# A recommendation kernel: its first two steps reordered, its feature towers and inner rounds moved

## The chip, the cores and the metric

The kernel runs on one core of a Trainium2 chip. The metric is the device time of one execution in microseconds (us); the kernel before took 1450.85 us, the median of three runs (1450.5 to 1451.88). An engine is named as in the profile: PE (TensorE, matmuls; PEld its weight loads), DVE (VectorE), ACT (ScalarE), POOL (GpSimd), SP (SyncE, here only a queue of transfers). "SPq", "ACTq" and "POOLq" are transfers being issued from that engine's instruction stream.

## The reference, cut to what matters

B is 1024, F is 7 features, C is 256 values per example (32 from the dense features, 32 from each of 7 sparse ones).

```python
dense_out = jnp.maximum(dense_features @ dw1 + db1, 0.0) @ dw2 + db2
idx = jnp.argmax(sparse_features[:, :, None] == tokenizers[None, None, :], axis=2)
gathered = emb_tables[jnp.arange(F)[None, :], idx]               # (B, 7, 64)
h = jnp.maximum(jnp.einsum('bfe,feh->bfh', gathered, sw1) + sb1, 0.0)
sparse_out = jnp.einsum('bfh,fho->bfo', h, sw2) + sb2            # (B, 7, 32)
concat = jnp.concatenate([dense_out, sparse_out.reshape(B, -1)], axis=1)
flattened = jnp.einsum('bi,bj->bij', concat, concat).reshape(B, -1)
logits = jnp.maximum(flattened @ pw1 + pb1, 0.0) @ pw2 + pb2     # pw1: (65536, 512)
return jax.nn.sigmoid(logits).squeeze()
```

## The kernel before, in words

**The product.** The outer product of the 256 values with themselves is symmetric, so the rows (i, j) and (j, i) of pw1 are added first and each pair is multiplied once. The pairs are dealt into 129 *steps*, a step being two tiles of 128 pairs. Each tile needs the products of the values (`prod`, 128 x 1024) and the summed weights (`w_ij`, 128 x 512). Both are split into a rounded head and a tail (`x_head`, `x_tail`, `w_head`, `w_tail`), and PE forms three terms (head by head, weight tail by head, head by tail) for 4 groups of 128 hidden units and 2 halves of the batch: 3 terms x 2 tiles x 8 PSUM banks = 48 matmuls of 512 columns a step (`step_products`). The sums stay in the 8 banks over all steps.

**Who does what in a step.** SP loads the weights, four steps ahead (`load_weights`). DVE runs, for step s: `sum_weights(s)`, `weight_tails(s-1)`, `spread_lower(s)` (two shuffles that lay the lower value of each pair over the lanes), `product_tails(s-1)`, `multiply(s)`. ACT makes the heads (`split_weights`, `split_products`). Heads and tails have two buffers, so ACT's head of step s waits until PE is through with step s-2.

**Rounds.** `ROUNDS` lists the steps in groups with one set of value rows each; `load_rows` fetches them from `features_dram`, where the features are stored as they become known. An INNER round (one step) takes pairs within one feature, BLOCK rounds pairs of features 2z and 2z+1, GROUP rounds all the rest.

**The start.** Step 0 needs only feature 0 (the dense one), step 1 features 0 and 1. PE transposes the dense input, forms its first layer (L811) and four *seed* matmuls (L822, L824), from which ACT writes the value rows of step 0 (L486) in two halves of the batch. Step 0 is built in four quarters (tile u, half h): DVE's `early_product`, ACT's `early_heads`, DVE's `early_tails`. Before the seeds stands a check of the token table: DVE compares, PE adds up (L816), DVE writes `bad_count`, which DVE and POOL read; where it is 0, as here, the branch with the slow search is skipped. Then DVE makes the table rows to fetch (`row`, L669), and POOL issues 8 indirect gathers for feature 1 (`first_in`, L437) and 48 for features 2 to 7 (`tower_in`, L443), 16 for each pair.

**The towers.** Feature 1 goes through PE, ACT, PE, ACT inside step 0 (L891, L896, L901, with L515, L518, L522). The pairs of features 2 to 7 go through three `tower_step`s: in steps 2, 5 and 8 PE puts eight transposes, two first-layer and two second-layer matmuls between the step's own products, in banks 6 and 7, whose sums are parked and added back. After each, ACT stores two features (L548), and SP's queue waits for that before the next rows.

PE, ACT, DVE and POOL each work in the order in which the code is written; each wait holds all that stands behind it on its engine.

## Time and profile before

| | |
|---|---|
| median of 3 runs | 1450.85 us |
| profiled execution | 1451.13 us, span 1449.4 us |
| PE | busy 1432.4 us, 99% |
| DVE | busy 1197.9 us, 83% |
| ACT | busy 397.1 us, 27% |
| POOL | busy 73.3 us, 5%, all in the first 98 us |
| HBM read | 160.52 MB, 111 GB/s over the span |

The span runs from the first to the last instruction of the profiled execution; the run's time is 1.7 us longer. In the profile's 40 slices PE shows a 6 in the first and 9s in all others. A matmul on f32 data counts as two instructions in the trace and one in the program's order. The profile prints a granted clock of 1.00 for PE in every microsecond up to 41, although its first matmuls are spaced as at half of that; up to there the spacing of the matmuls has to be read, not the column.

### The profile page before, as it was taken

The numbers are of one execution on the slowest core, as the hardware profiler recorded it, in microseconds if no ns is written. First come the engines' busy times: TensorE is split into PE (matmuls) and PEld (weight loads), VectorE is DVE, ScalarE is ACT, GpSimd is POOL, SyncE is SP. The second block draws the span as 40 slices with busy tenths as digits, with TensorE's granted clock in tenths as the row PEclk, the third lists the DMA queues.
The fourth block names the chain that finished last, engine by engine and source line by source line (L and its number), as shares of the span: only waits on it lengthen the run. The fifth ranks groups of instructions, "written<-read, shape, count | busy, mean of one in ns | idle before, by whom it ended". The sixth has DMA issues, their size and how long they took to land.

```text
span 1449.4 us, 15117 instructions
## 1 busy us (share of the span) xinstructions
PE 1432.4 (99%) x6254; PEld 1171.5 (81%) x6254; DVE 1197.9 (83%) x1064; ACT 397.1 (27%) x303; POOL 73.3 (5%) x69
## 2 busy tenths in 40 slices
PE   6999999999999999999999999999999999999999
PEld 3777888888888888888888888888888888888886
DVE  4977888888888888888888888888888888888883
ACT  3433222222222222222222322322322322322323
POOL 6850000000000000000000000000000000000000
PEclk9999999999999999999999999999999999999999
DMA  6654342442532533432235232252232332234420
GB/s 174 162 139 109 124 137 87 119 142 87 149 112 87 149 112 106 132 110 87 92 109 146 92 110 87 88 173 87 91 112 87 120 111 87 89 111 119 147 85 1
DMA packets 70209, 161.86 MB, mean 112 GB/s; under 512 B 13095, under 2 KB 13095, under 8 KB 70184
## 3 DMA queue, kind: packets, MB, share of 16 engines
q1 hardware_dynamic: 67248, 157.65, 35.0%
q0 software_dynamic: 2112, 2.89, 0.9%
q10 hardware_dynamic: 824, 1.07, 0.3%
q14 instruction: 19, 0.16, 0.0%
q8 instruction: 6, 0.10, 0.0%
HBM read 160.52 MB, written 1.05 MB: 111 GB/s over the span
## 4 chain that ended last, share of the span: by engine, by line
PE 98%; ACT 1%; DMA 0%; DVE 0%; SPq 0%; issue 0%; ACTq 0%
PE psum L832 97%; PE psum L932 0%; DMA w_d<-in_L_rec_dw 0%; PE psum L926 0%; PE psum L822 0%; PE psum L824 0%; PE psum L920 0%; DVE prod L713 0%; ACT x_head L482 0%; ACT rows L522 0%; PE psum L811 0%; ACT result L576 0%; PE psum L901 0%; PE psum L896 0%; PE psum L988 0%
## 5 line engine op out<-in xcount | busy, mean ns | idle before, releaser
L832 PE MATMUL psum<-x_head,w_head 128*128 128x512 f32 x2056 | 495.6, 391 | 5.0 <-ACT x_head L495 2.3
L832 PE MATMUL psum<-x_head,w_tail 128*128 128x512 f32 x2056 | 495.0, 390 | 0.0
L832 PE MATMUL psum<-x_tail,w_head 128*128 128x512 f32 x2056 | 493.1, 389 | 0.0
L832 PEld LDWEIGHTS psum<-x_head,w_head 128*128 128x128 f32 x2056 | 387.6, 189 | 88.5 <-ACT w_head L477 3.9
L832 PEld LDWEIGHTS psum<-x_tail,w_head 128*128 128x128 f32 x2056 | 385.7, 188 | 82.5 <-issue 2.4
L832 PEld LDWEIGHTS psum<-x_head,w_tail 128*128 128x128 f32 x2056 | 386.2, 188 | 81.4 <-issue 1.4
L477 ACT CAST w_head<-w_ij 128x1024 fp32r<-128x1024 f32 x129 | 135.6, 1051 | 991.8 <-PE psum L832 991.8
L682 DVE TENSOR_TENSOR w_tail<-w_ij,w_head 128x1024 fp32r<-128x1024 f32 x129 | 157.4, 1220 | 217.1 <-ACT w_head L477 217.1
L701 DVE STREAM_SHUFFLE prod<-rows 128x1024 f32<-128x1024 f32 x252 | 326.6, 1351 | 0.0
L688 DVE TENSOR_TENSOR x_tail<-prod,x_head 128x2048 fp32r<-128x2048 f32 x128 | 293.4, 2292 | 4.1 <-ACT x_head L482 4.1
L713 DVE TENSOR_TENSOR prod<-prod,rows 128x2048 f32<-128x2048 f32 x126 | 291.0, 2309 | 6.2 <-ACT rows L522 6.2
L482 ACT CAST x_head<-prod 128x2048 fp32r<-128x2048 f32 x128 | 244.0, 1906 | 8.7 <-DVE prod L713 8.7
L676 DVE TENSOR_TENSOR w_ij<-w_ij,w_ji 128x1024 f32<-128x1024 f32 x128 | 158.4, 1238 | 0.0
L443 POOL DMA_INDIRECT tower_in<-in_L_rec_emb_tables,row x48 | 59.9, 1248 | 14.6 <-issue 14.6
L437 POOL DMA_INDIRECT first_in<-in_L_rec_emb_tables,row x8 | 9.1, 1132 | 8.9 <-DVE row L669 6.8
L790 DVE SCALAR_TENSOR_TENSOR tower_in_t<-hidden,head_w,tower_in_t 128x512 f32<-128x512 f32 x6 | 4.5, 751 | 3.2 <-ACT hidden L571 3.0
L545 ACT ACTIVATE feat<-psum,bias 64x512 f32<-64x512 f32 x6 | 4.1, 684 | 7.0 <-PE psum L932 7.0
L932 PE MATMUL psum<-hidden,w 128*64 128x512 f32 x12 | 5.8, 605 | 0.0
L926 PE MATMUL psum<-tower_in_t,w 128*128 128x512 f32 x12 | 5.6, 592 | 0.0
L781 DVE SCALAR_TENSOR_TENSOR tower_in_t<-psum,head_b,parked 128x512 f32<-128x512 f32 x2 | 1.5, 750 | 4.6 <-PE psum L832 4.6
L811 PE MATMUL psum<-dense_t,w_d 13*64 13x256 f32 x8 | 1.1, 656 | 4.1 <-DMA w_d<-in_L_rec_dw 4.1
L571 ACT ACTIVATE hidden<-psum,head_b 128x512 f32<-128x512 f32 x6 | 4.1, 690 | 3.3 <-PE psum L832 3.3
(73 smaller groups left out, 82.3 us busy)
## 6 DMA issues: line engine op xcount, KB each, us to landing
w_ij<-in_L_rec_pw SPq DMA_DIRECT2D x255, 256.0 KB, 3.0
w_ji<-in_L_rec_pw SPq DMA_DIRECT2D x119, 512.0 KB, 4.8
rows<-features_dram SPq DMA_DIRECT2D x39, 512.0 KB
w_ji<-in_L_rec_pw SPq DMA_DIRECT2D x15, 256.0 KB, 4.6
rows<-features_dram SPq DMA_DIRECT2D x28, 128.0 KB
tower_in<-in_L_rec_emb_tables,row POOLq DMA_INDIRECT x48, 4.0
features_dram<-feat ACTq DMA_DIRECT2D x3, 256.0 KB, 2.9
w_ij<-in_L_rec_pw POOLq DMA_DIRECT2D x2, 256.0 KB, 4.5
```

Of the source, the lines that this page charges most:

```text
L437: pool.indirect_dma_start(out=first_in[:, 2 * j + h, :], out_offset=None, in_=emb_rows, in_offset=bass.IndirectOffsetOnAxis(ap=row[:, t, 0 ...
L443: pool.indirect_dma_start(out=tower_in[:, t, f - 1, :], out_offset=None, in_=emb_rows, in_offset=bass.IndirectOffsetOnAxis(ap=row[:, t, f: ...
L477: nc.scalar.copy(w_head[:, s % 2, 0:tiles, :], w_ij[:, s % W_RING, 0:tiles, :]).then_inc(w_head_ready, 1)
L482: nc.scalar.copy(x_head[:, s % 2, 0:tiles, :], prod[:, s % 2, 0:tiles, :]).then_inc(x_head_ready, 1)
L676: v.tensor_tensor(w_ij[:, slot, 0:tiles].rearrange(flat), w_ij[:, slot, 0:tiles].rearrange(flat), w_ji[:, slot, 0:tiles].rearrange(flat), ...
L682: v.tensor_tensor(w_tail[:, s % 2, 0:tiles, :], w_ij[:, s % W_RING, 0:tiles, :], w_head[:, s % 2, 0:tiles, :].bitcast(F32), ALU.subtract). ...
L688: v.tensor_tensor(x_tail[:, s % 2, 0:tiles, :], prod[:, s % 2, 0:tiles, :], x_head[:, s % 2, 0:tiles, :].bitcast(F32), ALU.subtract).then_ ...
L701: ins = v.stream_shuffle(prod[:, s % 2, u, :], rows[:, b, 1, :], spread_mask(s, u))
L713: ins = v.tensor_tensor(prod[:, s % 2], prod[:, s % 2], rows[:, b, 0:1, :].to_broadcast([P, 2, B]), ALU.mult)
L832: return pe.matmul(psum[:, bank, :], w[:, parity, u, nt * P:(nt + 1) * P], x[:, parity, u, cols(h)], start=start, stop=stop)
L926: pe.matmul(psum[:, tower_bank(h), :], w1[:, p, :], tower_in_t[:, p, cols(h)], start=True, stop=True).then_inc(layer1_done, 1)
L932: pe.matmul(psum[0:2 * S_OUT, tower_bank(h), :], w2[:, p, :], hidden[:, p, cols(h)], start=True, stop=True).then_inc(layer2_done, 1)
```

## The change

- POOL: the iota for `table_start` comes first; step 0's weights and one iota leave its queue; the 8 gathers for feature 1 stand ahead of the read of `bad_count`. A second set of them, in the branch that isn't taken, puts the rows right if the table isn't in order.
- DVE: `row` is made as soon as `query` is in; step 0's weights are summed by tile (`early_sum`), tile 1 behind the first quarter's product, and their tails are taken behind all four products; step 1's products are made in two halves.
- SP and ACT: the small loads stand before `tok` and before step 0's weights, of which SP loads tile 0 and ACT tile 1.
- ACT: head of tile 0 after two of the four row writes; head of the first quarter before the head of tile 1; step 1's weights are split after feature 1's rows.
- PE: 10, 3 and 6 dummy matmuls (`keep_warm`, in another data type than before); feature 1's tower is taken apart and laid between step 0's terms; step 1 begins with half of its first term.
- Towers in steps 2, 8 and 13; the INNER rounds of features 2 to 5 stand at steps 10, 11, 16 and 17, before at 26, 35, 44 and 53. PE's loop begins at step 16, before at 10.

On PE, at the start of the program, before (`ident` with `first_in` are feature 1's transposes):

```order
L822 MATMUL psum<-hidden_d,w_lane_d 128x512
L824 MATMUL psum<-hidden_d,w_lane_d 128x512
L832 MATMUL psum<-x_head,w_head 128x512 x6
L832 MATMUL psum<-x_head,w_tail 128x512 x6
L832 MATMUL psum<-x_head,w_head 128x512 x6
L832 MATMUL psum<-x_head,w_tail 128x512 x6
L832 MATMUL psum<-x_tail,w_head 128x512 x12
L891 MATMUL psum<-ident,first_in 128x128 x4
L896 MATMUL psum<-first_t,w_first 128x512
L901 MATMUL psum<-first_hid,w_lane_first 128x512 x2
```

and the same place now:

```order
L860 MATMUL psum<-hidden_d,w_lane_d 128x512
L862 MATMUL psum<-hidden_d,w_lane_d 128x512
L834 MATMUL psum<-warm 128x256 x6
L870 MATMUL psum<-x_head,w_head 128x512 x12
L921 MATMUL psum<-ident,first_in 128x128 x4
L870 MATMUL psum<-x_head,w_tail 128x512 x6
L929 MATMUL psum<-first_t,w_first 128x512
L870 MATMUL psum<-x_head,w_tail 128x512 x6
L936 MATMUL psum<-first_hid,w_lane_first 128x512 x2
L870 MATMUL psum<-x_tail,w_head 128x512 x12
```

24 of the 36 products that stood ahead of feature 1's tower now stand between its parts or behind it. On POOL, before the gathers, before the change:

```order
L417 IOTA tok_want 80x125
L419 IOTA table_start 128x56
L280 DMA w_ij<-in_L_rec_pw 128x1x512
L282 DMA w_ji<-in_L_rec_pw 128x1x512
L280 DMA w_ij<-in_L_rec_pw 128x1x512
L282 DMA w_ji<-in_L_rec_pw 128x1x512
L422 IOTA tower_in_t 128x1000
L425 TENSOR_LOAD bad_count
```

and now (the rows of the branch that isn't taken follow; then come the 48 tower gathers):

```order
L419 IOTA table_start 128x56
L421 MEMSET ident 128x128
L423 AFFINE_SELECT ident<-ident 128x128
L425 IOTA tok_want 80x125
L434 DMA first_in<-in_L_rec_emb_tables,row 128x64 x8
L445 TENSOR_LOAD bad_count
```

The read of `bad_count` stood ahead of all 56 gathers and now stands behind the first 8. On ACT, around the head of step 0's weights, before:

```order
L486 ACTIVATE rows<-psum,bias_lane 128x512 x4
L477 CAST w_head<-w_ij 128x1024
L495 CAST x_head<-prod 128x512 x2
L509 DMA features_dram<-rows 32x1024
L495 CAST x_head<-prod 128x512 x2
```

and now:

```order
L504 ACTIVATE rows<-psum,bias_lane 128x512 x2
L523 CAST w_head<-w_ij 128x512
L504 ACTIVATE rows<-psum,bias_lane 128x512 x2
L513 CAST x_head<-prod 128x512
L528 CAST w_head<-w_ij 128x512
```

The first quarter's head follows the last row write directly. The diff, cut to its core:

```diff
-    ROUNDS += [(BLOCK, 32, z, 4) for z in range(1, C // 64)]
+    for z in range(1, C // 64):
+        ROUNDS += [(BLOCK, 32, z, 4)] + [(INNER, 0, 2 * z + k, 1) for k in range(2 if z < 3 else 0)]
     for k in range(4):
-        ROUNDS += [(GROUP, 64, k, 8), (INNER, 0, 2 + k, 1)]
+        ROUNDS += [(GROUP, 64, k, 8)]
...
-    TOWER_STEPS = (2, 5, 8)
+    TOWER_STEPS = (2, 8, 13)
+    FEATURES_NEEDED = {2: (1,), 3: (2,), 6: (3,), 9: (4,), 10: (0,)}
...
-        warm = sb("warm", [P, 2 * P])
+        warm = sb("warm", [P, 2 * P], F32R)
...
-            sp.dma_start(tok[:], tokens.rearrange("(p n) -> p n", p=TOK_P)).then_inc(tok_loaded, 16)
             for q in (2, 3):
                 sp.dma_start(w1_d[32 * q:32 * q + D_DENSE, :], dw1).then_inc(w1_d_loaded, 16)
+            sp.dma_start(tok[:], tokens.rearrange("(p n) -> p n", p=TOK_P)).then_inc(tok_loaded, 16)
+            load_weights(sp, 0, tile=0)
...
+            pool.wait_ge(rows_ready, 1)
+            gather_first(first_gathered)
             pool.wait_ge(bad_ready, 1)
             bad = pool.value_load(bad_count[0:1, 0:1], min_val=0, max_val=TOK_P)
...
+            pool.sem_inc(first_settled, 1)
...
+            load_weights(act, 0, tile=1)
+            act.wait_ge(bias_d_loaded, 16)
-            act.wait_ge(bias_d_loaded, 3 * 16)
...
+            act.wait_ge(bias_lane_loaded, 2 * 16)
             lane_rows(0, 0, 1, 1)
             lane_rows(1, 0, 0, 0)
+            act.wait_ge(early_w_sum, 1)
+            nc.scalar.copy(w_head[:, 0, 0, :], w_ij[:, 0, 0, :]).then_inc(early_w_head, 1)
             lane_rows(2, 1, 1, 7)
             lane_rows(3, 1, 0, 6)
-            split_weights(0)
             early_heads(0)
+            act.wait_ge(w_summed, 1)
+            nc.scalar.copy(w_head[:, 0, 1, :], w_ij[:, 0, 1, :]).then_inc(w_head_ready, 1)
             early_heads(1)
+            early_heads(2)
...
-            split_products(1)
+            split_weights(1)
+            act.wait_ge(first_prod, 1)
+            nc.scalar.copy(x_head[:, 1, :, cols(0)], prod[:, 1, :, cols(0)]).then_inc(first_head, 1)
+            act.wait_ge(prod_ready, 2)
+            nc.scalar.copy(x_head[:, 1, :, cols(1)], prod[:, 1, :, cols(1)]).then_inc(x_head_ready, 1)
...
-            sum_weights(0)
+            def early_sum(u):
+                dve.wait_ge(early_w_loaded[u], 2 * 16)
+                v.tensor_tensor(w_ij[:, 0, u, :], w_ij[:, 0, u, :], w_ji[:, 0, u, :], ALU.add
+                                ).then_inc(w_summed if u else early_w_sum, 1)
+            early_sum(0)
             early_product(0)
+            early_sum(1)
             early_product(1)
-            weight_tails(0)
             early_product(2)
             early_product(3)
+            weight_tails(0)
...
-            dve.wait_ge(first_lane_ready, NH)
-            multiply(1)
+            dve.wait_ge(lower_spread, 1)
+            for h in range(NH):
+                dve.wait_ge(first_lane_ready, h + 1)
+                v.tensor_tensor(prod[:, 1, :, cols(h)], prod[:, 1, :, cols(h)],
+                                rows[:, 0, 0:1, cols(h)].to_broadcast([P, 2, HALF]), ALU.mult
+                                ).then_inc(prod_ready if h else first_prod, 1)
...
+            def keep_warm(n):
+                for _n in range(n):
+                    pe.matmul(psum[:, 5, 0:2 * P], warm[:, 0:P], warm[:], start=True, stop=True)
             pe.wait_ge(warm_ready, 1)
-            for _n in range(2):
-                pe.matmul(psum[:, 7, 0:2 * P], warm[:, 0:P], warm[:], start=True, stop=True)
+            keep_warm(10)
...
+            keep_warm(6)
+            pe.wait_ge(early_w_head, 1)
             pe.wait_ge(early_head, 1)
...
-            for step in range(1, 10):
+            for step in range(1, 16):
```

## Rows read from the trace of the kernel before

**Rows 1.** The page: an engine's busy time, share of span, instructions.

```profile
PE 1432.4 (99%) x6254; PEld 1171.5 (81%) x6254; DVE 1197.9 (83%) x1064; ACT 397.1 (27%) x303; POOL 73.3 (5%) x69
```

**Rows 2.** The chain of waits, whole span: start us, length us, what.

```profile
3.52 5.27 DMA w_d<-in_L_rec_dw
...
40.71 15.48 PE psum L832 x60
56.19 0.87 PE psum L920 x8
...
64.31 29.25 PE psum L832 x128
```

**Rows 3.** The timeline, 0 to 45 us, PE: start, us, what, [idle before <-releaser].

```profile
1.63 2.07 PE L799 MATMUL psum<-warm 128*128 128x256 f32 x4 [1.63 <-DVE warm L593]
...
10.89 2.04 PE L822 MATMUL psum<-hidden_d,w_lane_d 64*128 64x512 f32 x2 [0.81 <-ACT hidden_d L465]
...
16.14 1.91 PE L824 MATMUL psum<-hidden_d,w_lane_d 64*128 64x512 f32 x2
20.38 2.90 PE L832 MATMUL psum<-x_head,w_head 128*128 128x512 f32 x6 [2.32 <-ACT x_head L495]
...
31.89 1.10 PE L896 MATMUL psum<-first_t,w_first 128*128 128x512 f32 x2 [0.82 <-ACT first_t L515]
33.85 1.13 PE L901 MATMUL psum<-first_hid,w_lane_first 64*128 64x512 f32 x4 [0.87 <-ACT first_hid L518]
...
40.71 4.57 PE L832 MATMUL psum<-x_head,w_head 128*128 128x512 f32 x12 [1.89 <-ACT x_head L482]
```

**Rows 4.** Busy time by microsecond, PE alone: busy us (count), PEclk, DMA, GB/s.

```profile
42.00:43.00 1.00, 1.00 (x4) 0.50 0.49 78
```

**Rows 5.** The DMA issues of the page: engine, count, KB each, us to landing.

```profile
dense_in<-in_r_dense_features SPq DMA_DIRECT2D x1, 52.0 KB, 2.6
tok<-in_L_rec_tokenizers SPq DMA_DIRECT2D x1, 39.1 KB, 4.2
...
w_ji<-in_L_rec_pw POOLq DMA_DIRECT2D x2, 256.0 KB, 5.0
```

**Rows 6.** The timeline of DVE, 0 to 60 us.

```profile
3.03 0.22 DVE L602 TENSOR_TENSOR found<-query,valid 128x56 f32<-128x56 int32 x1
...
10.12 0.15 DVE L619 CAST bad_count<-psum 1x1 int32<-1x1 f32 x1 [2.22 <-PE psum L816]
11.42 0.22 DVE L669 TENSOR_TENSOR row<-found,table_start 128x56 uint32<-128x56 f32 x1 [1.15 <-issue]
...
23.78 2.53 DVE L736 TENSOR_TENSOR x_tail<-prod,x_head 128x512 fp32r<-128x512 f32 x4
...
36.34 2.29 DVE L713 TENSOR_TENSOR prod<-prod,rows 128x2048 f32<-128x2048 f32 x1 [6.18 <-ACT rows L522]
```

**Rows 7.** The timeline of ACT, 0 to 60 us.

```profile
12.97 0.69 ACT L486 ACTIVATE rows<-psum,bias_lane 128x512 f32<-128x512 f32 x1 [1.65 <-PE psum L822]
...
19.61 1.14 ACT L495 CAST x_head<-prod 128x512 fp32r<-128x512 f32 x2
...
38.66 1.90 ACT L482 CAST x_head<-prod 128x2048 fp32r<-128x2048 f32 x1 [2.36 <-DVE prod L713]
```

**Rows 8.** The timeline of POOL, 0 to 100 us.

```profile
12.04 1.63 POOL L437 DMA_INDIRECT first_in<-in_L_rec_emb_tables,row  x1 [6.76 <-DVE row L669]
...
22.09 1.13 POOL L437 DMA_INDIRECT first_in<-in_L_rec_emb_tables,row  x1 [0.30 <-issue]
...
44.52 1.90 POOL L443 DMA_INDIRECT tower_in<-in_L_rec_emb_tables,row  x1 [0.30 <-issue]
```

**Rows 9.** POOL's transfers into tower_in, issued at 44.4 to 46 us.

```profile
DMA to landing us min/median/max: 9.1/9.1/9.1
```

**Rows 10.** The same of 48 to 51 us.

```profile
DMA to landing us min/median/max: 6.3/6.5/6.7
```

**Rows 11.** The timeline of SP's queue, 40 to 175 us.

```profile
68.01 0.52 SPq L315 DMA_DIRECT2D rows<-features_dram  x1
```

More of the change, by code:

```diff
@@ L205, in rec_kernel @@
         lower_spread = sem("lower_spread")
-        w0_loaded = sem("w0_loaded")
+        early_w_loaded = [sem(f"early_w_loaded_{u}") for u in range(2)]
+        early_w_sum = sem("early_w_sum")
+        early_w_head = sem("early_w_head")
         w_loaded = [sem(f"w_loaded_{s}") for s in range(W_RING)]
@@ L430, in _ @@
                     pool.wait_ge(chunk_used, ch + 1)
-            emb_rows = emb.rearrange("f c e -> (f c) e")
-            pool.wait_ge(rows_ready, 1)
-            for j in range(BT // NH):
-                for h in range(NH):
-                    t = tile_at(h, j)
-                    pool.indirect_dma_start(
-                        out=first_in[:, 2 * j + h, :], out_offset=None, in_=emb_rows,
-                        in_offset=bass.IndirectOffsetOnAxis(ap=row[:, t, 0:1], axis=0),
-                    ).then_inc(first_gathered, 16)
+                pool.wait_ge(rows_fixed, 1)
+                gather_first(first_again)
+                pool.wait_ge(first_again, BT * 16)
+            pool.sem_inc(first_settled, 1)
             for f in range(1, F):
@@ L602, in _ @@
             link(v.tensor_tensor(found[:], query[:], valid[:], ALU.mult))
+            dve.wait_ge(pool_consts, 1)
+            v.tensor_tensor(row[:], found[:], table_start[:], ALU.add).then_inc(rows_ready, 1)
+            v.memset(w1[:], 0.0).then_inc(pairs_zeroed, 1)
+            v.memset(w2[:], 0.0).then_inc(pairs_zeroed, 1)
             dve.wait_ge(dense_transposed, 1)
@@ L666, in _ @@
                 dve.wait_ge(gen_step, end + 3)
-            dve.wait_ge(pool_consts, 2)
-            v.tensor_tensor(row[:], found[:], table_start[:], ALU.add).then_inc(rows_ready, 1)
+                dve.wait_ge(first_gathered, BT * 16)
+                v.tensor_tensor(row[:], found[:], table_start[:], ALU.add).then_inc(rows_fixed, 1)
             def sum_weights(s):
@@ L836, in step_products @@
                 pe.wait_ge(w_head_ready, step + 1)
+                if isinstance(step, int) and step == 1:
+                    pe.wait_ge(first_head, 1)
+                    for u in range(2):
+                        for bank in (0, 2, 4, 6):
+                            product(bank, 0, parity, u)
                 pe.wait_ge(x_head_ready, step + 1)
                 for u in range(2):
-                    for bank in range(8):
+                    for bank in (1, 3, 5, 7) if isinstance(step, int) and step == 1 else range(8):
                         product(bank, 0, parity, u)
@@ L863, in _ @@
                 product(bank, 0, 0, 0, start=True)
-            pe.wait_ge(w_tail_ready, 1)
-            for bank in range(6):
-                product(bank, 1, 0, 0)
+            pe.wait_ge(w_head_ready, 1)
             pe.wait_ge(early_head, 3)
@@ L872, in _ @@
                 product(bank, 0, 0, 1)
+            pe.wait_ge(lane_ready, 4)
+            pe.wait_ge(first_gathered, BT * 16)
+            pe.wait_ge(first_settled, 1)
+            for j in range(4):
+                ins = pe.transpose(psum[:, 6, j * P:(j + 1) * P],
+                                   first_in[:, 2 * j:2 * j + 2, :].rearrange("p t e -> p (t e)"), ident[:])
+            ins.then_inc(first_done, 1)
+            pe.wait_ge(w_tail_ready, 1)
+            for bank in range(6):
+                product(bank, 1, 0, 0)
+            pe.wait_ge(first_loaded, 7 * 16)
+            pe.wait_ge(first_t_ready, 1)
+            pe.matmul(psum[:, 7, :], w1_first[:], first_t[:], start=True, stop=True).then_inc(first_done, 1)
             for bank in range(6):
                 product(bank, 1, 0, 1)
+            pe.wait_ge(w2_first_ready, 1)
+            pe.wait_ge(first_hid_ready, 1)
+            for h in range(NH):
+                at = slice(E * h, E * h + E)
+                pe.matmul(psum[:, 6 + h, :], w2_lane_first[at, :], first_hid[at, :], start=True, stop=True
+                          ).then_inc(first_done, 1)
             pe.wait_ge(early_tail, 1)
@@ L966, in _ @@
                     step_products(step, step % 2, closing=step + 1 in TOWER_STEPS)
-            with pe.Fori(5, SQUARE_STEP // 2) as it:
+            with pe.Fori(8, SQUARE_STEP // 2) as it:
                 for parity in range(2):
```

94 lines of the change are left out of this document (42 added, 52 removed).

## The prediction, made before the changed kernel had run

> **What bounds the kernel now.** Read the busy shares first: PE 99% [rows 1], so a gain has to come out of PE's work or of the hundredth in which it waits. Then the chain of waits, for where that hundredth lies [rows 2]. From 64.31 us on, 128 products take 29.25 us, 0.2285 us each, and a step of 48 takes 10.97 us; nothing breaks the row. A tower step has the same parts at each of its three places. What can be won lies ahead of step 1, whose products start at 40.71 us. The timeline of PE shows what is lost there [rows 3]: nothing but small work up to 20.38 us; the first six products in 2.90 us, at the lower level of the clock (1.2 GHz); waits between the parts of feature 1's tower; 1.89 us idle before step 1; and then 12 products in 4.57 us, as the granted clock falls to 0.50, the 1.2 GHz level [rows 4]. To compare, I place step 1 where it would have to start to reach tower 0's transposes at 56.19 us with all 60 products at 0.2285 us: 56.19 - 13.71 = 42.48 us. The gain is 42.48 minus the same point in the changed kernel, less what stalls later.
>
> **The change, part by part.**
>
> *Small loads first.* The first layer starts when w1_d lands, 3.52 + 5.27 = 8.79 us [rows 2], though the dense input needed 2.6 us from issue [rows 5]. Step 0's 1 MB, in flight beside it from POOL's queue, is what goes; its four loads now follow at about 4.1 us (SP) and 5.2 us (ACT). SP issues the last w1_d at about 2.8 us; with the dense input's 2.6 us it lands at 5.4. Bounds: 4.5 us if it waited for nothing, 8.0 us with the 5.27 of before. I take 5.4, since no big load is ahead. What is late next is `dense_t`, at about 5.3, so the layer starts at 5.45, its results and ACT's two halves follow as before, and the seeds, which started 2.1 us after it (8.79 to 10.89, rows 3), start at 7.5. Beside this runs the table check. `tok` is issued at 3.45; with 2.6 us it lands at 6.05, with its old 4.2 us [rows 5] at 7.65. The check needs 1.0 us more for DVE and PE, then `bad_count` 0.15 [rows 6]; so `bad_ready` is at 7.2 or at 8.9. I take the first: the same cover is gone. The late `tok` is 1.4 us in the range.
>
> *Seeds to the first product.* ACT's first row write follows the first seed by 2.08 us (10.89 to 12.97), and the four are spaced by a seed's 1.71 us [rows 3, 7]: 9.6, 11.3, 13.0, 14.7. Weight tile 0 (issued at 4.1 and 4.7, at 5.0 us to landing as before, rows 5) is in by 9.7, DVE adds it in 0.65 us and ACT rounds it between its second and third row write: not on the path. The first quarter's head (0.62 us, half of the pair of rows 7) comes right after the fourth row write, at 15.3, and the first product at 16.05 us, 4.3 us earlier than 20.38. The 6 dummies behind the seeds end at about 15.6: covered; 19 dummies of 0.21 us are 4 us of PE in all, each set before a wait that is longer.
>
> *First terms and clock.* The next quarters are bound by DVE: products of quarters 1, 2, 3 end at 16.1, 17.6 and 19.0, the last head at 19.7. PE's 12 head products end by then plus three: at 20.7 if the clock rises between the ninth and tenth of them, at 21.3 at the 1.2 GHz level all the way, at 20.4 at 2.4 GHz. The fetch of feature 1 has to be there: `row` is made behind `found` (3.03 + 0.22, rows 6), so at 3.5 instead of 11.64; POOL's 8 gathers took 12.04 to 23.22 [rows 8] and now take 3.9 to 14.8; even with the 6.5 us to landing of rows 10 they are in by 20.4. No wait, with little to spare in that case.
>
> *Feature 1's tower between the terms.* Transposes 0.45 us, to 21.15; 6 products 1.37, to 22.55, while ACT copies (ready at 22.1); the first layer, two rows of 0.43 at the upper level, to 23.45 (it took 1.10 with its tail, rows 3); 6 products, to 24.85, while ACT does its ReLU (to 24.4); the second layer 0.95, to 25.8; 12 tail products, to 28.5, whose tails DVE has ready at 22.7 (2.53 us, rows 6); ACT's two row writes 26.05 to 27.3; the 12 products of banks 6 and 7, to 31.25. The idle stretches of before are filled by 24 products. DVE multiplies step 1 in two halves of 1.17 us from 26.7 (half of L713, rows 6), ACT rounds the second half by 30.1 (half of L482, rows 7): ahead of 31.25. So step 1 starts at 31.25, with no idle ahead of it for the clock to fall in: 11.2 us earlier than 42.48.
>
> *Tower 0's fetch, which isn't moved by as much.* PE reaches the transposes of step 2 at 31.25 + 13.71 = 44.96. They need the first 16 tower gathers. POOL begins them behind the first 8 and the read of `bad_count` (1.15 us on DVE, the idle time ahead of L669, rows 6), at about 16.3. It gets 8 through by 26.7; from there DVE works without a pause, where a gather can take 1.90 instead of 0.94 us, and in the order of before the 16th, then issued at 44.52 [rows 8], is issued at 39.4. In the trace, the time to landing there is 9.1 us, and 6.5 a little later [rows 9, 10], since step 5's weights and the next rows fill the queues; all of that hangs on DVE's tails, which move by 9.5 us. Issued at 39.4, the place of before is 48.9, where 6.5 us hold: it lands at 45.9. Bounds: 42 (2.6 us) to 48.5 (9.1 us), so a wait of 0 to 3.5 us; I take 0.9. What stood 2.6 us ahead of need before (44.52 + 9.1 = 53.6 against 56.19) is now late.
>
> *Towers in 2, 8, 13 and the rounds.* Tower parts and weight bytes are the same in number, so PE's work is unchanged: 0. The rows of a BLOCK round were issued when the tower's features were stored, at 68.01 [rows 11], 0.9 us before the end of tower step 2, for step 6, whose shuffles came at 82 us. Now rounds 6 and 9 (steps 12 and 18) stand 4 and 5 steps behind towers 8 and 13: as much room or more. In SP's queue, the weights of step 13 stand behind that wait, with over 8 us to spare. If this cover is gone, each late set of rows costs up to its landing, 3 to 7 us.
>
> *Sum.* 11.2 - 0.9 = 10.3 us; 1451.13 - 10.3 = 1440.8 us against the profiled execution's time (span 1449.4 and 1.7 around it). That one stands 0.28 above the median of 1450.85: 1440.5 us.
>
> **A rule weighed.** PE ran seeds from 10.89 to 18.05 without a pause, and the last was as slow as the first, 0.853 us a row (2.04 and 1.91 with the tail, rows 3): the lower level stayed. The Trainium skill, "TensorE: Matmul & The Clock Gate", Part 1 on the clock gate, has it that sustained matmul work brings the full clock and idling takes it back; by that, dummies of the product's data type ahead of the seeds would let them run at the upper level. Here f32 seeds did not raise it, and whether the new dummies do no row shows. Rival B is what it would make.
>
> **Rivals.**
> A (mine): seeds slow, tower 0's fetch the next limit.
> B: the clock is up for the seeds. Each takes 0.86, the fourth row write ends 2.6 us sooner, and DVE's chain then starts at about 13. Then feature 1's fetch (17.4 at 2.6 us to landing) holds the transposes, and step 1 starts at about 29; but tower 0's fetch holds PE again until 44 to 45.9. Gain 10.3 to 12.2: 1438.6 to 1440.5. For it: 13 dummies ahead. Against: 2 dummies of 2.07 us [rows 3] did nothing, and a wait of some 2 us lies behind them.
> C: less of the start is won: `w1_d` and `tok` land late among 1024 small pieces of the dense input and step 0's weights, or the clock falls once more. 1.4 to 2.5 us for the landings, 1.85 for the clock (4.57 less 12 x 0.2285, rows 3), up to 2.6 for tower 0: 1442 to 1446.
> D, slower than before: the moved rounds stall the middle. SP's queue stops at steps 12 and 18 for stored features, with the next weights behind it. It costs nothing until the store is over 8 us late, then all further delay reaches PE; it needs above 13 us, as two stalls of 7 us, to end at 1454. Against it: tower 1's 32 gathers end with the same pace about 25 us after tower 0's, near 70, and are needed at 112.
> E: the fetch for tower 0 doesn't bind: 1439.6.
>
> **How the numbers follow.** A 0.45, B 0.12, E 0.13, C 0.25, D 0.03, and 0.02 for a gain under 0.2%. This kernel can be told from no change from about 0.2% on (2.9 us, so below 1447.9 or above 1453.8). A, B, C and E are all faster: 0.95. The likeliest time is A's, 1440.5. The range goes from 1437.8, a little under B's low end, where the fetches are in time as well, to 1445, which leaves out only the top microsecond of C, and D.
>
> **What would show it.** First layer at 5.45, seeds at 7.5, first product at 16.05, step 1 at 31.25 with no idle time of PE between; a wait of about 0.9 us of tower 0's transposes for the gather; three tower steps of one length and no PE idle at steps 10 to 18; 128 products in 29.25 us. Wrong: seeds 0.43 us a row (B), seeds after 9 us or a granted clock of 0.50 after 25 us (C), SP's waits reaching DVE's sums or shuffles (D).

## The result, and the profile after

The changed kernel takes 1446.61 us in the median of 9 runs (1442.12 to 1451.35), the kernel before 1450.85 beside it (9 runs, 1449.95 to 1451.98): 0.9967 of its time, 95% interval 0.9953 to 0.9982. It is faster, by 4.2 us and not by the 10.3 forecast, and the time lies above the range. Its runs also spread over 9 us, those of the kernel before, beside it, over 2. The two runs with a mean granted clock of 1.00 took 1442.12 and 1443.98 us, the seven at 0.994 to 0.999 took 1446.10 to 1451.35.

The profiled execution took 1449.35 us (span 1447.7, mean granted clock 0.994), so it is one of the longer ones; it gains 1.8 us on the profiled execution of before (1451.13). The busy shares of the changed kernel's page read as before [rows 1], PE at 99%:

```profile
PE 1433.1 (99%) x6269; PEld 1174.5 (81%) x6269; DVE 1198.0 (83%) x1066; ACT 397.2 (27%) x305; POOL 80.6 (6%) x64
```

PE's timeline shows both where the time came from and where it went (start, length, what, and the idle time before with its releaser; it answers rows 3):

```profile
5.84 0.66 PE L849 MATMUL psum<-dense_t,w_d 13*64 13x256 f32 x8 [0.19 <-DVE dense_t L631]
...
7.65 1.09 PE L860 MATMUL psum<-hidden_d,w_lane_d 64*128 64x512 f32 x2 [1.03 <-ACT hidden_d L483]
...
10.20 1.91 PE L860 MATMUL psum<-hidden_d,w_lane_d 64*128 64x512 f32 x2
...
15.19 4.72 PE L870 MATMUL psum<-x_head,w_head 128*128 128x512 f32 x12
19.75 0.60 PE L921 MATMUL psum<-ident,first_in 128*128 128x128 f32 x4
...
30.57 3.79 PE L870 MATMUL psum<-x_head,w_head 128*128 128x512 f32 x16
...
41.45 2.88 PE L870 MATMUL psum<-x_head,w_head 128*128 128x512 f32 x12
52.18 1.97 PE L967 MATMUL psum<-ident,tower_in 128*128 128x128 f32 x8 [7.85 <-DMA tower_in<-in_L_rec_emb_tables,row]
53.80 3.30 PE L870 MATMUL psum<-x_head,w_tail 128*128 128x512 f32 x8
...
67.12 3.11 PE L870 MATMUL psum<-x_head,w_head 128*128 128x512 f32 x13
```

The start did what it was meant to: step 1 begins at 30.57 instead of the equivalent 42.48. Then tower 0's transposes, free to start at 30.57 + 13.71 = 44.28, start at 52.18. They wait 7.85 us for a gather, and the products behind them then run slowly: 8 take 3.30 us. Step 2 runs from 41.45 to 67.12, 25.67 us, and the tower steps 8 and 13 take 15.61 each (from 121.52 and from 180.66), so it is 10.06 us too long, and 11.91 - 10.06 = 1.85 is the gain of this execution (1451.13 - 1449.35 = 1.78). The stretches of one microsecond (PE busy and count, granted clock, DMA share, GB/s; they answer rows 4) show the clock's part behind the wait:

```profile
5.00:6.00 1.00, 0.81 (x9) 1.00 0.77 194
9.00:10.00 1.00, 1.00 (x2) 0.50 0.91 290
...
49.00:50.00 1.00, 0.00 (x0) 0.81 0.07 29
50.00:51.00 1.00, 0.00 (x0) 0.50 0.44 137
56.00:57.00 1.00, 1.00 (x5) 0.77 0.19 31
```

It fell to 0.50, the 1.2 GHz level, late in the wait, and was back in the microsecond from 56. So the wait cost 7.9 us and the clock the other 2.2. At the start the column has to be read with care. It prints 1.00 up to 8 us in every trace, also in one whose first layer takes 1.13 us and whose first seed 2.04, as here of e4, a kernel below with the same start:

```profile
5.84 1.13 PE L849 MATMUL psum<-dense_t,w_d 13*64 13x256 f32 x8
...
7.90 2.04 PE L860 MATMUL psum<-hidden_d,w_lane_d 64*128 64x512 f32 x2 [0.80 <-ACT hidden_d L483]
```

It is the 0.66 and 1.09 us of the changed kernel's profiled execution that show the upper level there.

What did the gather wait for? POOL's timeline (it answers rows 8):

```profile
30.55 0.94 POOL L460 DMA_INDIRECT tower_in<-in_L_rec_emb_tables,row  x1 [0.30 <-issue]
31.80 0.94 POOL L460 DMA_INDIRECT tower_in<-in_L_rec_emb_tables,row  x1 [0.30 <-issue]
33.05 7.53 POOL L460 DMA_INDIRECT tower_in<-in_L_rec_emb_tables,row  x1 [0.30 <-issue]
40.88 0.94 POOL L460 DMA_INDIRECT tower_in<-in_L_rec_emb_tables,row  x1 [0.30 <-issue]
42.13 7.59 POOL L460 DMA_INDIRECT tower_in<-in_L_rec_emb_tables,row  x1 [0.30 <-issue]
```

And DVE's over the same time (it answers rows 6):

```profile
32.94 2.35 DVE L713 TENSOR_TENSOR x_tail<-prod,x_head 128x2048 fp32r<-128x2048 f32 x1
35.13 2.35 DVE L738 TENSOR_TENSOR prod<-prod,rows 128x2048 f32<-128x2048 f32 x1
37.34 1.28 DVE L701 TENSOR_TENSOR w_ij<-w_ij,w_ji 128x1024 f32<-128x1024 f32 x1
38.47 1.28 DVE L707 TENSOR_TENSOR w_tail<-w_ij,w_head 128x1024 fp32r<-128x1024 f32 x1
...
39.62 1.39 DVE L726 STREAM_SHUFFLE prod<-rows 128x1024 f32<-128x1024 f32 x1
...
47.57 1.33 DVE L707 TENSOR_TENSOR w_tail<-w_ij,w_head 128x1024 fp32r<-128x1024 f32 x1
```

Read the two together. The gather of 33.05 begins 0.11 us into `x_tail` and ends at 40.58. Less the 0.94 us that a free gather takes, that is 39.64, where `w_tail` ends and the shuffle (39.62) has begun. Four instructions with two operands in SBUF stand in between, each begun before the one ahead had ended in the records. The second, 42.13 + 7.59 - 0.94 = 48.78, ends the same way behind the next run of four (`w_tail` of 47.57 ends at 48.90). Beside shuffles, which have one operand, these gathers take 0.94. The second of these two is the sixteenth tower gather, the one that the transposes need. It ended at 49.72 and landed at 52.18.

### The profile page after: what moved, and what is told of

Read it like the earlier page. It is cut to its first block, busy times and chain, and to the rows that moved or that the text cites. A ratio compares the mean times of both kernels' runs of the same rounds, so it can differ in the third digit from the quotient of the medians.

```text
span 1447.7 us, 15141 instructions
## 1 busy us (share of the span) xinstructions
PE 1433.1 (99%) x6269; PEld 1174.5 (81%) x6269; DVE 1198.0 (83%) x1066; ACT 397.2 (27%) x305; POOL 80.6 (6%) x64
## 4 chain that ended last, share of the span: by engine, by line
PE 96%; POOL 2%; DMA 1%; issue 1%; ACT 0%; DVE 0%; POOLq 0%
PE psum L870 95%; POOL tower_in L460 2%; DMA tower_in<-in_L_rec_emb_tables,row 1%; POOL first_in L434 1%; PE psum L979 0%; PE psum L973 0%; PE psum L967 0%; DMA query<-in_r_sparse_features 0%; ACT result L600 0%; PE psum L1035 0%; DVE tower_in_t L825 0%; ACT hidden L595 0%; DVE row L626 0%; DVE found L624 0%; DVE valid L622 0%
## 5 line engine op out<-in xcount | busy, mean ns | idle before, releaser
L500 ACT CAST x_head<-prod 128x2048 fp32r<-128x2048 f32 (+1 forms) x127 | 242.1, 1906 | 5.7 <-DVE prod L738 5.7
L701 DVE TENSOR_TENSOR w_ij<-w_ij,w_ji 128x1024 f32<-128x1024 f32 (+1 forms) x127 | 157.3, 1239 | 0.0
L460 POOL DMA_INDIRECT tower_in<-in_L_rec_emb_tables,row x48 | 71.9, 1498 | 14.6 <-issue 14.6
L967 PE MATMUL psum<-ident,tower_in 128*128 128x128 f32 x24 | 4.0, 324 | 7.8 <-DMA tower_in<-in_L_rec_emb_tables,row 7.8
L967 PEld LDWEIGHTS psum<-ident,tower_in 128*128 128x128 f32 x24 | 3.4, 169 | 8.5 <-DMA tower_in<-in_L_rec_emb_tables,row 8.3
L558 ACT COPY tower_in_t<-psum 128x512 f32<-128x512 f32 x6 | 3.3, 588 | 15.1 <-PE psum L967 15.1
L834 PEld LDWEIGHTS psum<-warm 128*128 128x128 f32 x19 | 4.2, 318 | 3.1 <-DVE warm L616 1.6
L726 DVE LOAD_MASK_SELECT prod<-rows x252 | 5.2, 21 | 1.7 <-DMA rows<-features_dram 1.7
L834 PE MATMUL psum<-warm 128*128 128x256 f32 x19 | 4.9, 425 | 1.6 <-DVE warm L616 1.6
```

Source lines behind the costliest of these rows:

```text
L460: pool.indirect_dma_start(out=tower_in[:, t, f - 1, :], out_offset=None, in_=emb_rows, in_offset=bass.IndirectOffsetOnAxis(ap=row[:, t, f: ...
L500: nc.scalar.copy(x_head[:, s % 2, 0:tiles, :], prod[:, s % 2, 0:tiles, :]).then_inc(x_head_ready, 1)
L701: v.tensor_tensor(w_ij[:, slot, 0:tiles].rearrange(flat), w_ij[:, slot, 0:tiles].rearrange(flat), w_ji[:, slot, 0:tiles].rearrange(flat), ...
L726: ins = v.stream_shuffle(prod[:, s % 2, u, :], rows[:, b, 1, :], spread_mask(s, u))
L834: pe.matmul(psum[:, 5, 0:2 * P], warm[:, 0:P], warm[:], start=True, stop=True)
L967: ins = pe.transpose(psum[:, tower_bank(h), j * P:(j + 1) * P], slots, ident[:])
```

## The experiments

**Is it the gather held by DVE, or the traffic?** The rivals: (P) POOL's gather is held by DVE's two-operand instructions and gets in only where there is a seam, a moment between two of them in which neither runs; (T) the gathers land late beside the weights, whatever DVE does; and the moved middle as a third. `e1_same` is the changed kernel once more. `e2_gaps` lets DVE wait, in steps below 12, for its own last instruction at three places: nothing is moved, but the next instruction can't begin ahead of the last one's end. `e3_light` fetches an eighth of the weights of steps 4 to 7, without the seams; the rest of the buffer keeps an earlier step's values, so its output leaves most of these weights out. `e4_tower3` moves tower 0 one step back.

```
e2_gaps, in DVE's loop over s:
+    if s < GAP_STEPS: dve.wait_ge(w_summed, sum_count(s))      # ahead of weight_tails
+    if s < GAP_STEPS: dve.wait_ge(x_tail_ready, s)             # ahead of multiply
+    if s < GAP_STEPS: dve.wait_ge(prod_ready, s + 1)           # behind it
e3_light:   cut[0] = 8 if 4 <= s < 8 else 1;  n = N_HID // cut[0];  w_ij[:, slot, u, 0:n] ...
e4_tower3:  TOWER_STEPS = (3, 8, 13)
```

> The changed kernel itself, for a second trace beside its nine times from 1442.1 to 1451.4. Theory P (DVE instructions with two SBUF operands, run one behind the other, keep POOL's gather from starting; it gets in only at some of the seams between them): another trace shows other gathers stretched, each still ends 0.94 us behind the end of such a DVE instruction, and tower 0's transposes wait 2 to 11 us, in step with the total time. Theory Q (the transfers of step 4 and 5's weights and rows fill the queues and hold the gather back): the same gathers are stretched each time, by about the same, with ends that do not fall on DVE's.

> DVE waits for its own last instruction before weight tails, products and the next weight sum in steps 2 to 11, so that no two of its two-operand instructions overlap; nothing else changes. Theory P: no gather takes more than about 3.3 us (one instruction of 2.3 and its own 0.94), the wait of tower 0's transposes is under 2 us, time 1439 to 1441 with a spread under 1.5 us. Theory Q: no change, about 1446.6 and a spread as before.

> The weights of steps 4 to 7 are fetched for an eighth of the columns only (the rest of the buffer keeps an earlier step's values, so the output differs): a quarter to a half of the traffic at 25 to 45 us is gone, DVE's work is the same. Theory Q: tower 0's gathers are no longer stretched, time about 1440. Theory P: gathers of several us remain, time 1442 to 1451 as for the changed kernel; what may go is the landing after issue.

> Tower 0 stands in step 3 and not in 2, 10.9 us later. Both theories: its transposes then wait 0 to 1 us instead of 9.9. But its features are stored about 10.9 us later too, and step 6's rows, which DVE shuffles in PE's step 4, 2.4 us behind its start, come about 3 to 6 us late; DVE has 1.6 us a step in hand, so PE waits 1 to 4 us once. Time 1440 to 1444. If the late rows cost nothing: 1439.5.

Measured:

| kernel | median us (range, runs) | ratio to before, 95% |
|---|---|---|
| e1_same | 1443.11 (1440.69 to 1445.98, 4) | 0.9929 [0.9902, 0.9956] |
| e2_gaps | 1440.95 (1440.45 to 1441.71, 4) | 0.9919 [0.9899, 0.9940] |
| e3_light | 1440.85 (1440.42 to 1449.63, 10) | 0.9928 [0.9905, 0.9950] |
| e4_tower3 | 1445.17 (1444.20 to 1446.21, 4) | 0.9945 [0.9925, 0.9965] |

In POOL's timeline of e1_same the long hold fell on a gather of tower 1 (43.30), so PE's wait was 3.11 us, not 7.85:

```profile
34.22 3.05 POOL L460 DMA_INDIRECT tower_in<-in_L_rec_emb_tables,row  x1 [0.31 <-issue]
37.58 1.90 POOL L460 DMA_INDIRECT tower_in<-in_L_rec_emb_tables,row  x1 [0.30 <-issue]
39.78 1.97 POOL L460 DMA_INDIRECT tower_in<-in_L_rec_emb_tables,row  x1 [0.30 <-issue]
42.05 0.95 POOL L460 DMA_INDIRECT tower_in<-in_L_rec_emb_tables,row  x1 [0.30 <-issue]
43.30 7.61 POOL L460 DMA_INDIRECT tower_in<-in_L_rec_emb_tables,row  x1 [0.30 <-issue]
```

and its PE:

```profile
48.61 1.63 PE L967 MATMUL psum<-ident,tower_in 128*128 128x128 f32 x8 [3.11 <-DMA tower_in<-in_L_rec_emb_tables,row]
```

The sixteenth gather, issued at 39.78, landed at 48.6: 8.8 us. In e3_light POOL is held just as long, and yet PE hardly waits. POOL, then PE, of e3_light:

```profile
34.45 7.53 POOL L465 DMA_INDIRECT tower_in<-in_L_rec_emb_tables,row  x1 [0.30 <-issue]
42.28 0.95 POOL L465 DMA_INDIRECT tower_in<-in_L_rec_emb_tables,row  x1 [0.30 <-issue]
43.54 7.62 POOL L465 DMA_INDIRECT tower_in<-in_L_rec_emb_tables,row  x1 [0.30 <-issue]
```

```profile
46.38 1.09 PE L972 MATMUL psum<-ident,tower_in 128*128 128x128 f32 x8 [0.66 <-DMA tower_in<-in_L_rec_emb_tables,row]
```

Issued at 42.28, landed by 46.4: 4.1 us. So the hold is not the traffic's doing, and the time from issue to landing is. Both theories hold, one behind the other: the hold sets the issue, the traffic the landing. The light weights alone so brought the median to that of e2, though theory P had been forecast at 1442 us or more for them; two of the ten executions still took 1449.3 and 1449.6, and neither was profiled. In e2_gaps the seams are there, 0.04 us wide (34.49 + 2.33 = 36.82, and the next begins at 36.86). DVE of e2_gaps, then POOL, then PE:

```profile
34.49 2.33 DVE L714 TENSOR_TENSOR x_tail<-prod,x_head 128x2048 fp32r<-128x2048 f32 x1
36.86 2.29 DVE L739 TENSOR_TENSOR prod<-prod,rows 128x2048 f32<-128x2048 f32 x1
```

```profile
34.50 0.95 POOL L461 DMA_INDIRECT tower_in<-in_L_rec_emb_tables,row  x1 [0.31 <-issue]
35.75 1.90 POOL L461 DMA_INDIRECT tower_in<-in_L_rec_emb_tables,row  x1 [0.30 <-issue]
37.95 2.02 POOL L461 DMA_INDIRECT tower_in<-in_L_rec_emb_tables,row  x1 [0.30 <-issue]
```

```profile
45.62 1.04 PE L974 MATMUL psum<-ident,tower_in 128*128 128x128 f32 x8
```

The gather of 35.75 ends at 37.65, less 0.94 is 36.71: it got in at about the seam of 36.8. It is the sixteenth one, 6.4 us ahead of the changed kernel's, and PE has no wait. Not all of these 6.4 us are the seams' doing. The fifteenth, at 34.50, began 0.01 us behind the start of `x_tail` and took 0.95 beside it, where those that began 0.11 (33.05, changed kernel) and 0.03 us behind one (43.54, e3) were held. That start can fall either way; what the seams bound is the length of a hold. The waits, which add work to DVE and take none away, brought the time from 1446.6 and 1443.1 to 1441.0. On the chip that e1 and e2 share, their intervals overlap. The step in time rests on this pair together with three later ones, each on one chip with the seams as the only difference: e7 and e6, e15 and e13, e18 and e17 (6.0, 5.6 and 2.5 us). The hold itself is clearer: in the traces of the twelve runs with seams no gather took more than 3.13 us, in six of the seven runs that have the new start and no seams one took 7.5 us or more (e4 is the seventh, 3.04). e4_tower3 shows that the wait can't simply be dodged: its transposes come at 56.23 without one, but step 8's wait 2.52 us for DVE, which adds tower 0's parked parts, and the clock falls behind it as well. As had been expected, tower 0's features are then stored too late for step 6: DVE stood 11.39 us for its rows, up to 83.01, and was without a pause and still late when PE reached step 8. The price, 1445.2 us in all, lies above the 1440 to 1444 of its forecast. PE of e4_tower3:

```profile
119.35 1.17 PE L967 MATMUL psum<-ident,tower_in 128*128 128x128 f32 x8 [2.52 <-DVE parked L771]
```

**Do the seams help the kernel before, and what do the moved towers bring?** `e5_gaps_before` is the kernel before with the three waits, `e6_gaps_oldmid` the changed start with the seams and the old middle, `e7_oldmid` the same without seams.

```
e6, e7:  TOWER_STEPS = (2, 5, 8), ROUNDS and FEATURES_NEEDED as before
```

> The kernel before with DVE's own waits of the second experiment. A control: if these waits alone bring time, the gain there was not the tower's fetch. Theory P: tower 0's gathers were not late before, so nothing changes: ratio to before 0.999 to 1.001. Rival (the waits help DVE or PE in some other way): faster by 1 us or more.

> With DVE's waits; towers back in steps 2, 5, 8 and the rounds in the order of before. The prediction priced the moved middle at 0: 1440.9 as in the second experiment, within 0.7. Rival: tower 1's 32 gathers, at 83 us instead of 116, are late: 1442 or more.

> The changed kernel without DVE's waits, with towers in steps 2, 5, 8 and the rounds of before. Theory P: the gathers are held by DVE at the seams for both towers 0 and 1, so a second wait can come at 83 to 86 us; time above the changed kernel's 1443 to 1447, up to 1455 in single executions. If the moved middle is worth nothing even then: the same as the changed kernel.

e5: 1451.06 us (10 runs), ratio 0.9978 [0.9961, 0.9994]. The medians are 0.7 us apart (before, beside it, 1451.75), and some of before's runs there reached 1458; the interval lies just below 1, outside the 0.999 to 1.001 of the forecast, so a small effect of the seams by themselves is not excluded. It is not by the gathers: tower 0's sixteenth is issued at 44.69, before at 44.52, and needed at 56, so no gather stood in anyone's way. e6: 1443.74 (5 runs from 1440.62 to 1444.66), 0.9923 [0.9894, 0.9952]. e7: 1449.71 (11 runs, 1441.20 to 1452.47), 0.9973 [0.9957, 0.9990]. e6 falls into two groups, 1440.6 to 1440.7 and 1443.7 to 1444.7. The profiled execution is of the second; none of its gathers took over 2.02 us, and PE waited 3.32 us all the same. What set it apart was the clock, at its upper level from about 5.3 to 9.0 us by the length of the matmuls (first layer 0.66 us, first seed 1.09), so that its first seeds ran fast and step 1 began at 30.08 instead of near 32. That start needs the sixteenth gather sooner, while here it went out later (38.36 against 35.75) and landed later still.

**What the parts of the start are worth.** All with seams. `e8_gaps_bigfirst` issues step 0's weights ahead of the small loads on SP and ACT; `e11_gaps_nodummy` leaves the dummy products out; `e14_gaps_late` makes `row` behind the table check, as before. `e9_gaps_again` is e2 again, `e10_gaps_light` e2 with e3's light weights (an eighth of them in steps 4 to 7).

```
e8:   +load_weights(sp, 0, tile=0) ahead of dense_in; +load_weights(act, 0, tile=1) first on ACT
e11:  -for _n in range(n):      +for _n in range(0):
e14:  row = found + table_start and rows_ready behind bad_count; no gather_first before it
```

> With DVE's waits; step 0's weights are issued first on SP (behind the query) and ACT, ahead of the small loads. The prediction's first term (small loads first: 3.4 us of w1_d's landing): first layer at 8 to 9 instead of 6 us, time 1443.5 to 1444.5. Rival (the landing was late for another reason, the gain came from the order of issue on ACT and SP alone): under 1 us lost.

> The second experiment's kernel again, for more executions. The first sixteen tower gathers are issued late or early by the place where DVE's unbroken stretch begins. If the clock's level at the seeds decides that (Theory P with T: a gather issued after 38 us lands only behind step 6's weights): two groups of times, 1440.5 to 1441.7 and 1443.5 to 1445. If DVE's waits cure everything: all at 1440.4 to 1441.7.

> DVE's waits and the weights of steps 4 to 7 for an eighth of the columns (the output differs). Theory T (what is left of the wait is the landing of a gather beside 2 to 3 MB of weights and rows, 7 to 9 us against 3): no wait of tower 0 in any execution, all times 1439.0 to 1441.7, no second group. Rival (POOL's own pace alone): as e9.

> DVE's waits, and all 19 dummy matmuls left out. The dummies raised the clock for the first layer and the first seed in some executions only (granted from 5.3 to 8.7 us), worth 1.3 to 1.7 us at step 1, which tower 0's fetch took back. So without them: never the early group, 1440.9 to 1441.9, no slower than e9's median by more than 1 us. Rival (the dummies carry the start): 1443 or more.

> DVE's waits; the rows of the table are made behind the check and POOL reads bad_count ahead of all gathers, as before. bad_count is written at 6.8 us, so POOL starts at about 8.6 instead of 4.0 and every gather is 4.6 us later: feature 1's lands at 22 to 23, its transposes wait 1.5 to 2.5 us, and the 24th gather is issued at 40 to 43, so that tower 0 waits 3 to 8 us: 1444 to 1450. If gathering feature 1 at once is worth nothing: 1440.5.

| kernel | median us (range, runs) | ratio to before, 95% |
|---|---|---|
| e8_gaps_bigfirst | 1445.19 (1445.15 to 1445.40, 5) | 0.9941 [0.9915, 0.9966] |
| e9_gaps_again | 1440.46 (1439.83 to 1442.18, 6) | 0.9914 [0.9896, 0.9932] |
| e10_gaps_light | 1440.50 (1440.03 to 1440.67, 4) | 0.9911 [0.9887, 0.9935] |
| e11_gaps_nodummy | 1441.22 (1440.60 to 1442.00, 6) | 0.9918 [0.9900, 0.9936] |
| e14_gaps_late | 1446.51 (1445.20 to 1446.93, 7) | 0.9961 [0.9946, 0.9976] |

The small loads ahead are worth 4.2 to 4.7 us (e8 against e2 and e9, which ran on other chips; its tower transposes came 4.7 us later than e2's). Gathering at once is worth 4.5 us against e16, on the same chip, and 5.6 to 6.1 against e2 and e9: without it feature 1's transposes wait 5.08 us, forecast 1.5 to 2.5, and the clock is at 0.50 from 22.8 to 29.6 us. Step 1 then begins at 37.73, 5.7 us behind e2's. The forecast wait of tower 0 for 3 to 8 us did not come: its sixteenth gather went out at 41.47, its transposes at 51.34 without idle time. PE of e14_gaps_late:

```profile
24.46 1.08 PE L923 MATMUL psum<-ident,first_in 128*128 128x128 f32 x4 [5.08 <-issue]
```

The dummies are worth 0.8 us at most (e11 against e9, on one chip), and the light weights nothing once the seams are there.

**The two groups, and a version that has neither wait.** `e13_gaps_oldmid` and `e16_gaps` compare the middles on one chip. `e12_gaps_latetr` (again as `e17_gaps_latetr`) sets tower 0's three parts behind 20, 26 and 32 of step 2's products instead of 12, 20 and 28, with seams; `e18_latetr` does so without. `e15_oldmid` is e7 again.

```
e12:  -transposes, layer1, layer2 behind low[0:12], [12:20], [20:28]
      +marks = {20: transposes, 26: layer1, 32: layer2} if p == 0 else {12: ..., 20: ..., 28: ...}
```

> DVE's waits, and in step 2 the transposes, first and second layer of tower 0 stand behind 20, 26 and 32 of the 36 products of banks 0 to 5, before behind 12, 20 and 28: 1.8 us later. Theory P with T: the wait of the slow group shrinks by 1.8 us and, under 2 us, the clock does not fall: at most 1442.5, median 1440.0 to 1441. PE may wait up to 0.9 us for the second layer's results.

> The sixth experiment's kernel again (DVE's waits; towers in 2, 5, 8 and the rounds of before), now beside e16 on one chip. If the moved middle is worth nothing once DVE leaves seams: the median of e16 within 0.7 us, and e6's 1443.7 was the group in which tower 0 waits, met more often by chance. If it is worth something: 1.5 us or more above e16, with PE waiting in step 5.

> The seventh experiment's kernel again (no waits of DVE, towers in 2, 5, 8), for a trace of one of its slow executions: its eleven times ran from 1441.2 to 1452.5 and the one trace was of the fastest. Theory P: PE waits in step 2 or step 5 or both for gathers that DVE held back, 3 to 11 us in all. Rival: PE waits in steps 6 to 20 for rows or weights, since SP's queue is held by stored features.

> The second and ninth experiments' kernel on this chip, as the reference of the other three: 1440.3 to 1441.2, ratio 0.991 to 0.993.

> The twelfth experiment's kernel again, since e16 met an execution of 1445.7 that e9 had not. In the group whose start is early, tower 0's gathers were 3.3 us late with the transposes behind 12 products; behind 20 they are 1.5 us late and the clock should stay: that group at 1439 to 1442.5, the other at 1440.4 to 1441, median under 1441.5, nothing above 1443.

> Tower 0's parts later in step 2 as in e12, without DVE's waits. Theory P: DVE still holds gathers, which makes them 3 to 9 us late; 1.8 us of that are taken off: median 1441.5 to 1445, single executions to 1449. If the place of the transposes is all that mattered: as e17.

| kernel | median us (range, runs) | ratio to before, 95% |
|---|---|---|
| e12_gaps_latetr | 1440.43 (1439.21 to 1440.76, 6) | 0.9911 [0.9892, 0.9929] |
| e13_gaps_oldmid | 1441.63 (1440.45 to 1444.57, 6) | 0.9932 [0.9913, 0.9952] |
| e15_oldmid | 1447.19 (1441.20 to 1449.39, 9) | 0.9963 [0.9948, 0.9979] |
| e16_gaps | 1442.00 (1440.48 to 1445.66, 6) | 0.9927 [0.9909, 0.9945] |
| e17_gaps_latetr | 1440.42 (1439.18 to 1440.75, 6) | 0.9921 [0.9909, 0.9934] |
| e18_latetr | 1442.89 (1442.17 to 1449.04, 6) | 0.9951 [0.9933, 0.9968] |

e16's median, 1442.0, lies above the 1440.3 to 1441.2 of its forecast. Its slowest execution (1445.66) was the profiled one and shows the early group again. PE of e16_gaps:

```profile
7.60 1.09 PE L867 MATMUL psum<-hidden_d,w_lane_d 64*128 64x512 f32 x2 [0.99 <-ACT hidden_d L484]
...
47.91 1.97 PE L974 MATMUL psum<-ident,tower_in 128*128 128x128 f32 x8 [3.34 <-DMA tower_in<-in_L_rec_emb_tables,row]
```

Its sixteenth gather was issued at 39.16, because an earlier one had been held 3.05 us in spite of the seams. With the later place of tower 0 (e12, e17) no execution was above 1440.8, and the fastest, 1439.2, were two of e17's (mean granted clock 0.996, the others' 1.00) and one of e12's (0.998). By their clock they are the early group, which now ends first; none of them was the profiled one, so that is inferred. Without the seams the later place is not enough: in e18 a gather was held 7.47 us, the sixteenth went out at 42.2, and PE of e18_latetr waited:

```profile
49.57 1.09 PE L974 MATMUL psum<-ident,tower_in 128*128 128x128 f32 x8 [2.04 <-DMA tower_in<-in_L_rec_emb_tables,row]
```

This is also the plainest measure of the traffic: with all the weights, 49.57 - 42.21 = 7.4 us from issue to landing, and 4.1 for the gather that e3 issued at 42.28 beside an eighth of them. The clock stayed at 1.00 behind this wait.

The middles differ by 0.4 us with seams (e13, e16), within their spread. The version with seams and the later place has the lowest median, 1440.4 us, ahead of both kernels; e9, with the seams alone, had 1440.5 on another chip.

## Why the prediction was wrong

- **The start: right.** First layer at 5.84 (forecast 5.45), seeds at 7.65 (7.5), first product at 15.19 here and 16.4 in most others (16.05), feature 1's transposes at 19.75 here and 20.9 to 21.2 in others (20.7), step 1 at 30.57 here and 31.7 to 32.0 in e1, e2 and e9 (31.25), with no idle time of PE ahead of it. The win was 11.9 us in the profiled execution and 10.7 in e1, against the 11.2 of the sum. Small loads first alone measured 4.2 to 4.7 us (e8), a little above the 3.4 expected of it.
- **Tower 0's fetch: the step that failed.** The prediction named it as the next limit and priced it at 0.9 us, with 3.5 as the bound. It cost 10.06 us in the profiled execution (4.92 in e1), the clock's share with it. It was not for a late start: the tower gathers began at 14.16, not at the 16.3 of the forecast. Two terms were too small. The gather's duration: the text let one gather take 1.90 instead of 0.94 us, the longest of rows 8, as if a gather met one DVE instruction at a time. The issue time so came out at 39.4; it was 42.13, and then the sixteenth gather itself took 7.59. And the landing: 6.5 us were taken from rows 10 and 9.1 from rows 9 kept as the bound; e1 measured 8.8 for an issue at 39.78, though DVE's tails and the weights behind them had moved up. With 39.8 and 8.8 us the wait comes out at 3.6 against step 1 at 31.25, at 3.2 against e1's 31.74, where 3.11 were measured: here the prediction's upper bound of the landing was the value to take. (The 8.8 is measured in this same trace; what was to be forecast is only that it lies near 9.1.) For e1's profiled execution the sum then closes: 1451.13 - 10.7 + 4.92 = 1445.35, measured 1445.4 (span 1443.7 and 1.7 around it).
- **The clock behind the wait: not priced.** A wait of 3.5 us was thought to cost 3.5. Late in the waits of 7.85 (changed), 3.32 (e6) and 3.34 (e16), and right behind those of 3.11 (e1) and 2.83 (e15), the granted clock fell to 0.50 and stayed there for 3 to 7 us: 2.2 us more in the profiled execution, 1.8 in e1 (4.92 - 3.11) and e15, 1.6 in e6, 2.8 in e16, and 1.9 behind the 2.52 of e4. Behind the 2.04 us of e18 it stayed up; before, the idle 1.89 us ahead of step 1 had a fall behind them, so the length of the wait alone does not tell. Rival C had spoken of the clock falling again, in the start, where it did not; its sign, 0.50 after 25 us, did show, at 49.6 us and for another reason.
- **The moved middle: right.** No wait of PE at steps 10 to 18, towers 8 and 13 at 15.6 us each, nothing between the two middles with seams. Without seams the old middle was no faster in 20 runs (1449.7 and 1447.2) than the changed kernel in 13 (1446.6 and 1443.1); why it was rather slower stays open, since the chips differed. The one trace of a slower execution (e15) has the same wait in step 2, 2.83 us, and none in step 5. "Three tower steps of one length" fell with the fetch.
- **The rivals.** C's time (1442 to 1446) lies nearest, but its mechanism was not the one: the start was won in full. B was right in its cause in some executions and not in its result. The dummies did lift the clock, from about 5.3 to 8.7 us here: the first layer took 0.66 us and the first seed half its time. E did not hold for this kernel; with seams, where the fetch does not bind, 1440.5 to 1441.0 us were measured (e2, e9), a microsecond above its 1439.6. D left no trace.
- **The rule weighed.** Here rows show the upper level behind the products of `warm` in some executions (the first layer's 0.66 us above) and not in others (1.13 in e4, whose first seed took 2.04), while the seeds did not hold it (0.50 in the microsecond from 9). The Trainium skill, "TensorE: Matmul & The Clock Gate", Part 1, has sustained matmul work as the switch; the trace agrees for the dummies in some executions alone. What it gave was 0.9 to 1.9 us of earlier start (step 1 at 30.08 to 30.81 against 31.74 to 32.01), which the fetch then took back and more: in the one trace that e6 and e16 each have, the early start goes with a time among their slowest, with tower 0 in its old place.

The long hold is shown by the kernels with seams, which removed it, and the time with it, by changing only the spacing of DVE's instructions. Why an instruction that overlaps its forerunner by 0.16 us in the records leaves no room, and why a gather gets in at some such joints (1.90 in rows 8) and not at others, is not shown; the width of the overlap does not tell, as e18's long hold has joints of 0.07 us. The Trainium skill, "SBUF — State Buffer", section "SBUF: two separate sides", says that VectorE with two SBUF inputs and a GpSimd operation that reads SBUF contend for one port pair: whichever "starts first gets the pair for the whole instruction; the other fully blocks". The trace agrees on the block, and in the main on which instructions do it (7.5 us beside two-operand ones, 0.94 beside shuffles; the 0.95 of e2's gather at 34.50 is an exception by a hundredth of a microsecond); for one instruction at a time the rule would give at most the 2.4 us of `x_tail`, and what ran here was four without a chance between them.

## What to carry to other kernels

Where POOL issues gathers beside a busy DVE, allow for a hold as long as the whole run of two-operand DVE instructions ahead, not as one of them (7.6 us here); if a consumer is near, put a seam of a few hundredths of a microsecond between them (a wait of DVE on its own last instruction), or the consumer later, and better both. When a start is pulled forward, work out the issue and the landing of every fetch behind it anew, and take the upper bound of the landing where the weight stream has moved forward too. A wait of PE can cost more than its length, as the clock's fall comes on top (1.6 to 2.8 us here).

## What had not been expected of the hardware

- One gather of POOL took 0.94 us alone and up to 7.6 beside four DVE instructions in a row. Three seams of about 0.04 us in such a run cut the longest to 3.1 (e2) and the time by 2.2 to 6.0 us (e2 against e1, and the pairs e6 and e7, e13 and e15, e17 and e18).
- The landing of a small gather took 2.5 us from the end of its issue at 49.7 us, where the queues were nearly empty (DMA share 0.07, changed kernel), about 7 beside step 6's weights (e1: 41.75 to 48.6), and 3.2 with these weights cut to an eighth (e3: 43.2 to 46.4).
- The same kernel has two starts, by whether the first layer and the first seed find the clock at its upper level (0.66 and 1.09 us, or 1.13 and 2.04); step 1 then begins at 30.1 to 30.8 instead of 31.7 to 32.0 (e6, e16 against e2, e9).
